# Attention stage: where the statistics of the four residual tiles of a row of blocks are taken

## The chip, the cores and the metric

The kernel runs on one core of one Trainium2 chip. The metric is the device time of one execution in microseconds (us), the median of several runs. Everything is float32. The engines are TensorE (PE in the profile; PEld is its weight load), VectorE (DVE), ScalarE (ACT), GpSimd (POOL) and SyncE (SP), which here issues all DMA transfers. Each has a queue of its own and works in the order of that queue; they meet at semaphores.

## The reference

The input is four images of 96x96 tokens with 128 channels. Four blocks follow one another, each with a group norm in front and a residual addition behind:

```python
x = x + _L0_conv_ref(_gn(x), ...)   # shifted, dilated window attention, then a projection
x = x + _L1_conv_ref(_gn(x), ...)   # grouped 3x3 convolution, batch norm, relu
x = x + _L2_conv_ref(_gn(x), ...)   # 1x1 and 3x3 convolutions
x = x + _L3_conv_ref(_gn(x), ...)   # the same with other weights
```

The change lies in the first block. What it must compute, and what the next group norm needs of it:

```python
attn = jnp.einsum('bhnd,bhmd->bhnm', q * SCALE, k)      # 8 heads, windows of 64 tokens
attn = jax.nn.softmax(attn + mask, axis=-1)
out = jnp.einsum('bhnm,bhmd->bhnd', attn, v)
out = out.reshape(Bs * H * W, C) @ W_proj + b_proj      # added to x
m = jnp.mean(g, axis=(1, 2, 4)); s = jnp.var(g, axis=(1, 2, 4))   # group norm of the sum
```

## The kernel before, in words

The image tensor stays in SBUF as `x_res`, channels on the 128 partitions and tokens along the free dimension. The attention stage (`attention_stage`) takes 256 tokens at a time: four windows of 64 tokens that share a 16x16 block of an image. An image has 6 rows of 6 such blocks. So there are 4 x 6 = 24 rows of blocks (`BlockRow`, numbered 0 to 23) with 6 steps each (j = 0 to 5), 144 steps in all. `all_steps` writes for every engine a prologue, the 144 steps and a tail; the program is unrolled, and the order of the work on each engine is the order of these functions.

What an engine does in step n (place j of its row):

- TensorE: scores of block n (L629), values of block n+1 (L614), the turning of the probabilities of block n-1 (L640), projection of block n+2 to q and k (L601), weighting of the values of block n-1 with the turned probabilities (L653), and, in steps 1 to 4 of every row but the first, the output projection of one of the four residual tiles of the row before (`project`, L668).
- VectorE: for each half p of the block the maximum over keys (`reduce_max`, L548) and the difference to it (L551), in the last row of an image (a masked row, r = 5) with a masking `min` (L545) in front; then k's bias and rotation tables for block n+2 (`turn_k`, L529, twice); then, in steps 2 to 5 of every row but the first, `add_projection` (L569 and L572); then for each half the sum of the exponentials (L559) and its reciprocal (L561).
- ScalarE: exponential of each half (L488), copy of the values (L451), two copies of turned probabilities (`turn_back`, L505), q's bias (L459), copies of the attention's output into `at_o` (L471, L474), normalised input of block n+3 (L440).
- GpSimd: k of block n+2 (L397), both halves of the probabilities times the reciprocal sums (L423), the rotation of q (L404, L410).
- SyncE: the spread of k into a block-diagonal form by DMA (L360), and in step 5 the store of the finished tiles of a row (L373).

A residual tile is 384 columns of `x_res`. `add_projection` adds one projected tile and the bias to it and, behind a wait on that very addition, takes the mean and variance of the sum (`bn_stats`). These 96 small results are read only after the stage, by `group_norm_stage` of the next block (L249), behind a barrier of all engines. The projection of the next tile waits for the addition of the tile before (`added`), since both use one bank, `ps_p`. The last four tiles are projected, added and counted in the tail.

Of the kernel before, what the change touches and what calls it, by code (L numbers as in the profile page):

```python
# [30 lines left out]
ROW_STEPS = SIDE // 16  # L31
# [6 lines left out]
TILE = TR * SIDE  # L38
# [48 lines left out]
def wait(eng, sem, n):  # L87

    if not isinstance(n, int) or n > 0:
        eng.wait_ge(sem, n)  # L90
# [187 lines left out]
class BlockRow:  # L278
# [8 lines left out]
    def starts(self, j):  # L287

        return self.first and j == 0

    def ahead(self, j, images):

        n = (self.number * ROW_STEPS + j + 3) % (images * STEPS)
        return n // STEPS, n * QUAD
# [8 lines left out]
def attention_stage(sh, weights, x_dram):  # L303
    nc, B = sh.nc, sh.images
    with ExitStack() as ctx:
# [21 lines left out]
        s = {n: sh.sem(f"at_{n}") for n in (  # L327
            "bv_done", "b_out", "zeroed", "xn", "v", "k",
            "qk", "k_turned", "q_kept", "q_turned",
            "q_r", "k_r", "v_bd", "scores", "limited", "top", "shifted", "exped", "summed", "inv",  # L330
            "normed", "turned", "copied", "pv", "o_buf", "projected", "added",
            "counted", "x_stored")}
# [3 lines left out]
        def all_steps(eng, prologue, step, tail):  # L336


            prologue()
            for b in range(B):  # L340
                for r in range(ROW_STEPS):
                    row = BlockRow(b, r)
                    for j in range(ROW_STEPS):
                        step(row.number * ROW_STEPS + j, j, row)
            tail(BlockRow(B, 0))
# [4 lines left out]
        @block.sync  # L350
        def _(sp):
            sp.wait_ge(s["zeroed"], 5)

            def spread(q, i):

                sp.wait_ge(s["k_r"], q + 1)
                if not is_prologue(q):
                    sp.wait_ge(s["scores"], q - 1)
                for h in range(HEADS // 2):
                    sp.dma_start(k_bd[i][h::HEADS // 2, h, :], k_r[i][h::HEADS // 2, :]).then_inc(kbd_in[i], 16)  # L360

            def prologue():
                spread(0, 0)
                spread(1, 1)

            def store_x(row):

                sp.wait_ge(s["added"], row.number * 4 + 1)
                t = row.tile_before(0)
                run = 3 if row.r == 0 else 4  # L370
                for t, run in ((t, run), (row.tile_before(3), 1))[:5 - run]:
                    at = slice(t * TILE, (t + run) * TILE)
                    sp.dma_start(x_dram[:, at], sh.x[:, at]).then_inc(s["x_stored"], 16)  # L373

            def step(n, j, row):
                spread(n + 2, j % 2)
                if j == ROW_STEPS - 1 and not row.first:
                    store_x(row)

            all_steps(sp, prologue, step, store_x)  # L380
            sp.wait_ge(s["x_stored"], 16 * (B * ROW_STEPS + B))
            sp.wait_ge(kbd_in[0], 64 * (last_step // 2))
            sp.wait_ge(kbd_in[1], 64 * (last_step // 2))
# [132 lines left out]
        @block.vector  # L516
        def _(dve):
            dve.wait_ge(s["bv_done"], 1)
            nc.vector.tensor_tensor(b_out[:, :], ps_p[:, 0:1], bias[:, 5:6], ALU.add).then_inc(s["b_out"], 1)
            dve.sem_inc(s["added"], 1)  # L520
            dve.sem_inc(s["shifted"], 2)

            def turn_k(q):

                dve.wait_ge(s["k"], q + 1)
                wait(dve, s["k_r"], q)
                for m, at in ((2, T_CK), (3, T_SK)):
                    table = tables[:, at:at + WIN].unsqueeze(1).broadcast_to([P, 4, WIN])
                    last = nc.vector.scalar_tensor_tensor(  # L529
                        turn[m][:, :].rearrange("p (w n) -> p w n", w=4),  # L530
                        ps_k[:, (m - 2) * QUAD:(m - 1) * QUAD].rearrange("p (w n) -> p w n", w=4),
                        bias[:, m:m + 1], table, ALU.add, ALU.mult)
                last.then_inc(s["k_turned"], 1)

            def step(n, j, row):
                i = j % 2
                dve.wait_ge(s["scores"], n + 1)
                for p in range(2):
                    src = ps_s[:, :, QUAD * p:QUAD * (p + 1)].rearrange("p b (h m) -> p b h m", m=WIN)
                    out = prob[i][p][:, :, :].rearrange("p (b h) m -> p b h m", b=2)  # L540
                    split = [P, 2, HEADS // 2, WIN]
                    dve.wait_ge(s["turned"], n * 2 + p + 1)
                    if row.masked:
                        table = tables[:, T_LIM:T_LIM + WIN].unsqueeze(1).unsqueeze(1).broadcast_to(split)
                        nc.vector.tensor_tensor(out, src, table, ALU.min).then_inc(s["limited"], 1)  # L545
                        src = out
                        dve.wait_ge(s["limited"], row.b * (2 * ROW_STEPS) + 2 * j + p + 1)
                    nc.vector.reduce_max(top[p][:, :].rearrange("p (b h) -> p b h", b=2), src, AX.X)\  # L548
                        .then_inc(s["top"], 1)
                    dve.wait_ge(s["top"], 2 * n + p + 1)  # L550
                    nc.vector.tensor_tensor(  # L551
                        out, src, top[p][:, :].rearrange("p (b h) -> p b h", b=2).unsqueeze(3).broadcast_to(split),
                        ALU.subtract).then_inc(s["shifted"], 1)
                turn_k(n + 2)
                if j >= 2 and not row.first:
                    add_projection(row, j - 2)
                for p in range(2):
                    dve.wait_ge(s["exped"], 2 * n + p + 1)
                    nc.vector.reduce_sum(total[p][:, :], prob[i][p][:, :, :], AX.X).then_inc(s["summed"], 1)  # L559
                    dve.wait_ge(s["summed"], 2 * n + p + 1)  # L560
                    nc.vector.reciprocal(inv[i][p][:, :], total[p][:, :]).then_inc(s["inv"], 1)  # L561

            def add_projection(row, i):

                t = row.tile_before(i)
                p = row.number * 4 - 4 + i
                dve.wait_ge(s["projected"], p + 2)
                xt = sh.x[:, bass.ds(t * TILE, TILE)]
                nc.vector.scalar_tensor_tensor(xt, ps_p[:, 0:TILE], b_out[:, 0:1], xt,  # L569
                                               ALU.add, ALU.add).then_inc(s["added"], 1)  # L570
                dve.wait_ge(s["added"], p + 2)
                nc.vector.bn_stats(sh.stats[:, bass.ds(t * 6, 6)], xt).then_inc(s["counted"], 1)  # L572

            def tail(row):
                for i in range(4):
                    add_projection(row, i)

            def prologue():
                turn_k(0)
                turn_k(1)  # L580

            all_steps(dve, prologue, step, tail)

        @block.tensor
        def _(pe):
# [60 lines left out]
            def weigh(n, k):  # L646
                pe.wait_ge(s["copied"], n * 2 + 4)
                ahead = min(n + 3, B * STEPS + 1) if isinstance(n, int) else n + 3
                pe.wait_ge(s["v_bd"], ahead)
                pe.wait_ge(s["o_buf"], n + 1)  # L650
                for wdw in range(4):
                    for hp in range(4):
                        last = nc.tensor.matmul(  # L653
                            ps_o[32 * hp:32 * (hp + 1), WIN * wdw:WIN * (wdw + 1)], v_bd[k][:, wdw, hp, :],
                            prob_t[wdw // 2][:, hp, WIN * (wdw % 2):WIN * (wdw % 2 + 1)],
                            start=True, stop=True)
                last.then_inc(s["pv"], 1)
# [1125 lines left out]
```

## Time and profile before

| | |
|---|---|
| median of 3 runs | 2324.82 us (2323.87 to 2324.83) |
| the profiled execution | 2317.36 us, its span 2315.6 us |
| mean granted TensorE clock | 0.962 of full speed |
| busy over the span | PE 87%, PEld 46%, DVE 73%, ACT 50%, POOL 46% |
| attention stage | from about 90 us to about 1068 us of the span |

The span is the time from the first to the last instruction in the trace; the execution's own time is 1.8 us longer. The profile was taken in one execution, the median over others. Busy shares are averages over all stages; the attention stage is a little over 40% of the span, and only there anything is moved.

### The profile page before, as it was taken

The page shows a single profiled execution, that of the slowest core. Times are in us where ns is not written, and L with a number is a line of the kernel's source. Part 1 is how long each engine was busy: PE and PEld are TensorE (multiplying, and loading weights), DVE is VectorE, ACT ScalarE, POOL GpSimd, SP SyncE. Part 2 cuts the span into 40 slices and gives each one's busy share as a digit, 9 for nine tenths or more (in the row PEclk, how much of TensorE's full clock was granted, in tenths as well). Part 3 has the DMA queues.
Part 4 walks back from the last instruction along what each step waited for, and adds up shares of the span by engine and source line. Part 5 has one row for each costly group of instructions (what it writes and reads, how often), then busy time and mean ns, then how long its engine had stood idle before and what let it go on. Part 6 is the DMA issues. An engine that isn't in the chain of part 4 may idle for free. (4 is left out here: it accounts for less than half of the span.)

```text
span 2315.6 us, 72190 instructions
## 1 busy us (share of the span) xinstructions
PE 2016.2 (87%) x29330; PEld 1068.7 (46%) x29330; DVE 1700.2 (73%) x3482; ACT 1150.2 (50%) x2577; POOL 1060.1 (46%) x1228
## 2 busy tenths in 40 slices
PE   5699889997999799986999279888999999999996
PEld 5455555554555455543566023333444433333332
DVE  5698999899888989893333788887776665566653
ACT  5576666765666566662223345444443433333330
POOL 0477777776777677765910364332222211111100
PEclk9899999999999999997999599999999999999997
DMA  7211101111111011101444777775444443444444
GB/s 269 85 37 37 49 34 36 50 36 47 36 50 36 33 50 36 51 33 57 103 102 104 273 268 228 212 238 160 128 130 141 139 119 101 122 123 125 123 102 110
DMA packets 225593, 243.72 MB, mean 105 GB/s; under 512 B 125680, under 2 KB 192496, under 8 KB 225264
## 3 DMA queue, kind: packets, MB, share of 16 engines
q1 hardware_dynamic: 225264, 239.10, 34.4%
q8 instruction: 235, 3.85, 0.7%
q14 instruction: 94, 0.77, 0.1%
HBM read 92.45 MB, written 89.65 MB: 79 GB/s over the span
## 5 line engine op out<-in xcount | busy, mean ns | idle before, releaser
L1235 POOL TENSOR_SCALAR l_x<-l_x,l_scale,l_shift 128x384 f32<-128x384 f32 x192 | 149.9, 781 | 597.0 <-PE banks L1653 590.5
L423 POOL TENSOR_TENSOR at_prob<-at_prob,at_inv 128x512 f32<-128x512 f32 x288 | 294.2, 1042 | 116.7 <-DVE at_inv L561 111.5
L488 ACT ACTIVATE at_prob<-at_prob 128x512 f32<-128x512 f32 x288 | 182.0, 632 | 306.8 <-DVE at_prob L551 306.7
L1611 PE MATMUL banks<-l_a,l_taps 128*32 128x384 f32 x3456 | 313.1, 493 | 19.6 <-ACT l_r L1307 19.6
L1626 PE MATMUL banks<-l_above,l_taps 128*32 128x384 f32 x1728 | 307.4, 489 | 4.5 <-issue 3.7
L1626 PE MATMUL banks<-l_below,l_taps 128*32 128x384 f32 x1728 | 306.1, 489 | 0.0
L1318 ACT ACTIVATE l_above<-l_below 96x384 f32<-96x384 f32 x144 | 75.5, 524 | 438.2 <-DVE l_below L1497 225.9
L601 PE MATMUL banks<-at_xn,at_w 128*64 128x256 f32 x2336 | 287.6, 389 | 3.2 <-ACT at_xn L440 3.2
L1483 DVE COPY l_old<-l_a 32x384 f32<-32x384 f32 x576 | 242.7, 421 | 11.4
L640 PE MATMUL banks<-const,at_prob 128*128 128x128 f32 x1152 | 184.6, 287 | 52.3 <-POOL at_prob L423 50.9
L404 POOL TENSOR_TENSOR at_turn<-at_turn,at_tables 128x256 f32<-128x256 f32 x292 | 215.4, 759 | 1.7 <-ACT at_turn L459 1.7
L1611 PEld LDWEIGHTS banks<-l_a,l_taps 128*32 128x32 f32 x3456 | 119.9, 110 | 192.0 <-issue 192.0
L1497 DVE SCALAR_TENSOR_TENSOR l_below<-banks,p_b,l_old 128x384 f32<-128x384 f32 x144 | 88.9, 617 | 159.7 <-PE banks L1626 155.3
L601 PEld LDWEIGHTS banks<-at_xn,at_w 128*64 128x64 f32 x2336 | 156.2, 138 | 92.6 <-issue 27.9
L918 PE MATMUL banks<-x_res,c_w 32*32 32x475 f32 (+3 forms) x5760 | 181.7, 554 | 7.6 <-issue 7.4
L559 DVE TENSOR_REDUCE at_total<-at_prob 128x8 f32<-128x512 f32 x288 | 187.8, 652 | 0.0
L1626 PEld LDWEIGHTS banks<-l_above,l_taps 128*32 128x32 f32 x1728 | 109.4, 110 | 169.3 <-issue 165.7
L548 DVE TENSOR_REDUCE at_top<-banks 128x8 f32<-128x512 f32 x240 | 163.7, 682 | 24.6 <-PE banks L629 24.1
L1653 PE MATMUL banks<-l_x,l_m_b 128*32 128x384 f32 x1536 | 168.2, 507 | 12.1 <-ACT l_a L1294 11.6
L551 DVE TENSOR_TENSOR at_prob<-banks,at_top 128x512 f32<-128x512 f32 x240 | 165.9, 691 | 8.2
L1664 PE MATMUL banks<-l_rows,p_m 128*32 128x384 f32 x1536 | 168.6, 508 | 3.8 <-DVE l_x L1464 3.8
L640 PEld LDWEIGHTS banks<-const,at_prob 128*128 128x128 f32 x1152 | 121.9, 141 | 92.1 <-POOL at_prob L423 83.8
(162 smaller groups left out, 3555.0 us busy)
## 6 DMA issues: line engine op xcount, KB each, us to landing
l_x<-both SPq DMA_DIRECT2D x48, 768.0 KB, 4.5
l_rows<-l_r SPq DMA_DIRECT2D x768, 48.0 KB, 2.0
l_work<-both SPq DMA_DIRECT2D x36, 768.0 KB, 5.6
at_k_bd<-at_k SPq DMA_DIRECT2D x584, 32.0 KB, 1.8
load_raw<-in_x SPq DMA_DIRECT2D x36, 512.0 KB, 4.4
both<-l_x SPq DMA_DIRECT2D x24, 768.0 KB, 3.8
out<-l_x SPq DMA_DIRECT2D x24, 768.0 KB, 4.5
both<-x_res SPq DMA_DIRECT2D x20, 768.0 KB, 3.5
```

Source lines behind the costliest of these rows:

```text
L404: last = nc.gpsimd.tensor_tensor(grid, grid, tables[:, at:at + WIN].unsqueeze(1).broadcast_to([P, 4, WIN]), ALU.mult)
L423: nc.gpsimd.tensor_tensor(prob[i][p][:, :, :], prob[i][p][:, :, :], inv[i][p][:, :].unsqueeze(2).broadcast_to([P, HEADS, WIN]), ALU.mult). ...
L488: nc.scalar.activation(prob[j % 2][p][:, :, :], prob[j % 2][p][:, :, :], ACT.Exp).then_inc(s["exped"], 1)
L559: nc.vector.reduce_sum(total[p][:, :], prob[i][p][:, :, :], AX.X).then_inc(s["summed"], 1)
L601: last = nc.tensor.matmul(out[part, :], w[:, m * P + P // 2 * half:m * P + P // 2 * (half + 1)], xn[i][:, :], start=True, stop=True)
L640: last = nc.tensor.transpose(ps_t[p][:, hp * P:(hp + 1) * P], prob[i][p][:, 2 * hp:2 * hp + 2, :].rearrange("p h m -> p (h m)"), sh.const[ ...
L918: last = nc.tensor.matmul(out[:, r0:r1, c0:c1], w[quarter(r), dy + 1, dx + 1, :], image[quarter(r), top + r0 + dy:top + r1 + dy, c0 + dx:c ...
L1483: last = nc.vector.tensor_copy(grid(old[q][block_rows(i), k % OLD_RING[q], :]), a[block_rows(q), k % A_RING, 1 + i:1 + i + 3 * TR + 1:TR, ...
L1611: last = nc.tensor.matmul(grid(acc(k)[block_rows(c), :]), e[kind_of(k)][:, dy + 1, dx, :], a[:, k % A_RING, rows_, dx:dx + SIDE], start=(d ...
L1626: last = nc.tensor.matmul(grid(acc(k)[block_rows(c), :]), d[kind_of(k)][:, i, dx, block_rows(c)], of[i][:, groups(k), dx:dx + SIDE], start ...
L1653: last = nc.tensor.matmul(ps_a[block_rows(c), :], m1_b[:, column(k), block_rows(c)], x_tile(t), start=True, stop=True)
L1664: last = nc.tensor.matmul(grid(ps_f[block_rows(c), :]), m3[:, kind_of(k), block_rows(c)], rows[:, k % ROWS_RING, i:i + TR, :], start=True, ...
```

## The change

In steps 2 to 5 of a row VectorE only adds the projected tile. The statistics of that row's four tiles are taken in the first two steps of the next row, two in each, at the same place of the step (behind `turn_k`, ahead of the sums). Row 1 therefore takes none, and the tail takes eight: four of the row before, one behind each addition, and the last four in a row at the end.

```diff
+    def previous(self):
+
+        return BlockRow((self.number - 1) // ROW_STEPS, (self.number - 1) % ROW_STEPS)
...
                 if j >= 2 and not row.first:
                     add_projection(row, j - 2)
+                if j < 2 and row.number >= 2:
+                    for t in (2 * j, 2 * j + 1):
+                        count_tile(row.previous(), t)
                 for p in range(2):
                     dve.wait_ge(s["exped"], 2 * n + p + 1)
...
                 nc.vector.scalar_tensor_tensor(xt, ps_p[:, 0:TILE], b_out[:, 0:1], xt,
                                                ALU.add, ALU.add).then_inc(s["added"], 1)
-                dve.wait_ge(s["added"], p + 2)
+
+            def count_tile(row, i):
+
+                t = row.tile_before(i)
+                xt = sh.x[:, bass.ds(t * TILE, TILE)]
+                dve.wait_ge(s["added"], row.number * 4 - 2 + i)
                 nc.vector.bn_stats(sh.stats[:, bass.ds(t * 6, 6)], xt).then_inc(s["counted"], 1)
 
             def tail(row):
                 for i in range(4):
                     add_projection(row, i)
+                    count_tile(row.previous(), i)
+                for i in range(4):
+                    count_tile(row, i)
```

Two places of VectorE's order show it. In the changed file the lines stand lower: L533 is the old L529, L576 the old L569 (addition), L584 the old L572 (statistics), L566 and L568 the old L559 and L561 (sums and reciprocals), L552 and L555 the old L548 and L551.

The first place is VectorE in a step from 2 to 5 of an ordinary row, from `turn_k` to the last reciprocal; at_total0 and at_total1 belong to the two halves. Before:

```order
L529 SCALAR_TENSOR_TENSOR at_turn2<-banks,at_bias,at_tables 128x256
L529 SCALAR_TENSOR_TENSOR at_turn3<-banks,at_bias,at_tables 128x256
L569 SCALAR_TENSOR_TENSOR x_res<-banks,at_b_out,x_res 128x384
L572 BN_STATS stats<-x_res 128x6
L559 TENSOR_REDUCE at_total0<-at_prob10 128x8
L561 RECIPROCAL at_inv10<-at_total0 128x8
L559 TENSOR_REDUCE at_total1<-at_prob11 128x8
L561 RECIPROCAL at_inv11<-at_total1 128x8
```

The same place in the changed kernel:

```order
L533 SCALAR_TENSOR_TENSOR at_turn2<-banks,at_bias,at_tables 128x256
L533 SCALAR_TENSOR_TENSOR at_turn3<-banks,at_bias,at_tables 128x256
L576 SCALAR_TENSOR_TENSOR x_res<-banks,at_b_out,x_res 128x384
L566 TENSOR_REDUCE at_total0<-at_prob10 128x8
L568 RECIPROCAL at_inv10<-at_total0 128x8
L566 TENSOR_REDUCE at_total1<-at_prob11 128x8
L568 RECIPROCAL at_inv11<-at_total1 128x8
```

The statistics are gone from between the addition and the first sum; nothing else of the step moved.

The second place is VectorE in step 0 (and, alike, in step 1) of a row from row 2 on. Before:

```order
L548 TENSOR_REDUCE at_top1<-banks 128x8
L551 TENSOR_TENSOR at_prob01<-banks,at_top1 128x512
L529 SCALAR_TENSOR_TENSOR at_turn2<-banks,at_bias,at_tables 128x256
L529 SCALAR_TENSOR_TENSOR at_turn3<-banks,at_bias,at_tables 128x256
L559 TENSOR_REDUCE at_total0<-at_prob00 128x8
L561 RECIPROCAL at_inv00<-at_total0 128x8
```

And in the changed kernel:

```order
L552 TENSOR_REDUCE at_top1<-banks 128x8
L555 TENSOR_TENSOR at_prob01<-banks,at_top1 128x512
L533 SCALAR_TENSOR_TENSOR at_turn2<-banks,at_bias,at_tables 128x256
L533 SCALAR_TENSOR_TENSOR at_turn3<-banks,at_bias,at_tables 128x256
L584 BN_STATS stats<-x_res 128x6 x2
L566 TENSOR_REDUCE at_total0<-at_prob00 128x8
```

Two statistics of the row before now stand between `turn_k` and the first sum.

## Rows read from the trace of the kernel before

**Rows 1.** Waits from 110 to 1060 us: who waited for whom, total, times, longest

```profile
PE banks L640 <- POOL at_prob L423: 49.3, 111, 2.8
PE banks L653 <- ACT at_prob_t L505: 42.7, 65, 1.7
PE banks L668 <- DVE x_res L569: 6.0, 14, 0.8
```

**Rows 2.** Timeline of row 14, TensorE, L601: start us, us, engine, line, operation

```profile
649.61 1.95 PE L601 MATMUL banks<-at_xn,at_w 128*64 128x256 f32 x16
...
655.21 1.95 PE L601 MATMUL banks<-at_xn,at_w 128*64 128x256 f32 x16
...
661.23 1.95 PE L601 MATMUL banks<-at_xn,at_w 128*64 128x256 f32 x16
...
667.95 1.95 PE L601 MATMUL banks<-at_xn,at_w 128*64 128x256 f32 x16
...
674.67 1.95 PE L601 MATMUL banks<-at_xn,at_w 128*64 128x256 f32 x16
...
688.10 1.95 PE L601 MATMUL banks<-at_xn,at_w 128*64 128x256 f32 x16
```

**Rows 3.** Timeline of row 14, TensorE, from step 1 to step 2

```profile
657.13 0.65 PE L653 MATMUL banks<-at_prob_t,at_v_bd 128*32 128x64 f32 x32
...
657.72 0.91 PE L668 MATMUL banks<-at_o,at_w 128*128 128x384 f32 x2
...
658.56 1.09 PE L629 MATMUL banks<-at_k_bd,at_q 64*64 64x256 f32 x16
...
663.62 0.65 PE L653 MATMUL banks<-at_prob_t,at_v_bd 128*32 128x64 f32 x32 [0.45 <-ACT at_prob_t L505]
```

**Rows 4.** Timeline of row 14, VectorE, steps 1 to 3

```profile
656.35 0.87 DVE L529 SCALAR_TENSOR_TENSOR at_turn<-banks,at_bias,at_tables 128x256 f32<-128x256 f32 x2 [0.37 <-PE banks L601]
...
657.14 0.68 DVE L559 TENSOR_REDUCE at_total<-at_prob 128x8 f32<-128x512 f32 x1
...
659.72 0.69 DVE L548 TENSOR_REDUCE at_top<-banks 128x8 f32<-128x512 f32 x1 [0.88 <-PE banks L629]
...
669.09 0.87 DVE L529 SCALAR_TENSOR_TENSOR at_turn<-banks,at_bias,at_tables 128x256 f32<-128x256 f32 x2
...
669.88 0.61 DVE L569 SCALAR_TENSOR_TENSOR x_res<-banks,at_b_out,x_res 128x384 f32<-128x384 f32 x1
...
670.52 0.56 DVE L572 BATCH_NORM_STATS2 stats<-x_res 128x6 f32<-128x384 f32 x1
...
671.00 0.67 DVE L559 TENSOR_REDUCE at_total<-at_prob 128x8 f32<-128x512 f32 x1
```

**Rows 5.** Timeline, VectorE, pairs of 384-column statistics in later stages

```profile
1361.24 0.99 DVE L1393 BATCH_NORM_STATS2 stats<-l_work 128x6 f32<-128x384 f32 x2
1176.49 1.12 DVE L881 BATCH_NORM_STATS2 stats<-c_y 128x6 f32<-128x384 f32 x2 [4.90 <-ACT c_y L861]
```

**Rows 6.** Timeline of masked row 17, VectorE, steps 0 to 3; TensorE's L668

```profile
763.01 0.65 DVE L545 TENSOR_TENSOR at_prob<-banks,at_tables 128x512 f32<-128x512 f32 x1
770.03 0.65 DVE L545 TENSOR_TENSOR at_prob<-banks,at_tables 128x512 f32<-128x512 f32 x1
777.75 0.69 DVE L545 TENSOR_TENSOR at_prob<-banks,at_tables 128x512 f32<-128x512 f32 x1 [0.62 <-PE banks L629]
785.88 0.69 DVE L545 TENSOR_TENSOR at_prob<-banks,at_tables 128x512 f32<-128x512 f32 x1
783.90 0.89 PE L668 MATMUL banks<-at_o,at_w 128*128 128x384 f32 x2 [0.37 <-DVE x_res L569]
```

**Rows 7.** End of the stage: timeline, SyncE's waits, its queue at L305

```profile
1064.59 0.56 DVE L572 BATCH_NORM_STATS2 stats<-x_res 128x6 f32<-128x384 f32 x1
SPq L305 <- DMA both<-x_res: 2.4, 1, 2.4
L305 SPq COMPARE_BRANCH  x1: 38/38/38, 1067.9 to 1067.9; - x1
```

## The prediction

> **What bounds the kernel now.** I read the waits of the attention stage first, then one row of blocks in the timeline, engine by engine, since no engine there is busy all the time. In [rows 1] the reader sees that TensorE waits 49.3 us for GpSimd's normalised probabilities (L423 before L640) and 42.7 us for ScalarE's copies of the turned ones (L505 before L653), and 6.0 us for VectorE's residual addition. So two loops through several engines share the pace, and VectorE is in both. I call a step by its j (0 to 5) in its row.
>
> The first is the loop of the sums: TensorE's input projection (L601), VectorE's turn of k (L529), the sums (L559), GpSimd's normalisation, TensorE's turn of the probabilities (L640), the next L601. From L601 to L529 it is 1.14 us (655.21 to 656.35), to L559 another 0.79 (656.35 to 657.14), to the next L601 another 3.67 (671.00 to 674.67): 5.60, which is the distance of the first two starts of L601 in [rows 2]. In steps 2 to 5 addition and statistics stand between L529 and L559, which are then 1.91 apart (669.09 to 671.00 in [rows 4]), 1.12 more: 5.60 + 1.12 = 6.72, the distance from 667.95 to 674.67.
>
> The second is the loop of the softmax: scores (L629), VectorE's L548 and L551, exponential, copies of v and of the turned probabilities on ScalarE, L653, the residual projection (L668) in steps 1 to 4, next scores. From one L653 to the next it takes 6.49 with L668 (657.13 to 663.62 in [rows 3]), and 0.84 less without it (657.72 to 658.56), 5.65. No statistic stands in it.
>
> The starts of L601 over a row are 5.60, 6.02, 6.72 and 6.72 apart, then 13.43 for two more, 38.49 in all (649.61 to 688.10 in [rows 2]). 5.60 and the four of 6.72 are the loop of the sums; 6.02 is TensorE's own work between L653 and L601 with nothing waited for. 15 of the stage's 24 rows run like this one. Four are masked and longer ([rows 6]), three follow a masked one, row 0 has neither additions nor statistics, and row 1 comes behind row 0.
>
> **The change part by part.** 96 statistics are removed from behind the additions and 96 added elsewhere: none in row 1, four in each of rows 2 to 23 as two pairs (steps 0 and 1), eight in the tail. No DMA and no other engine's instruction moves. Steps 2 to 5 keep the addition. The wait on the addition just issued goes; the new waits on additions of a row ago were met long before.
>
> Cost of an addition alone: with the wait the statistic starts 0.64 after the addition, 0.03 behind its end (669.88, 0.61 long, to 670.52). Instructions with no wait on each other start before the end of the one in front: the statistic is 0.56 long and L559 starts 0.48 behind it, the two L529 are 0.87 long and L569 starts after 0.79. So an addition alone should add 0.61 - 0.08 = 0.53, at most 0.64. VectorE then gives back 1.12 - 0.53 = 0.59 in each of four steps.
>
> The Trainium skill says otherwise (VectorE: DVE Perf Modes, "The DRAIN you can't avoid"): the next operation starts only when the pipe is empty, and a semaphore between two operations costs nothing. By that the addition stays at 0.64 and the sum below would end 2.4 us higher (0.11 in each of 22 rows), at 2326.6; the same section allows an earlier start where nothing holds the next one, and the overlaps of 0.08 in [rows 4] fit that.
>
> Cost of a pair: two such statistics back to back take 0.99 from first start to last end where nothing paces them, and 1.12 where ScalarE's tiles may pace them ([rows 5]). Less 0.08 of overlap with what follows, a pair adds 0.91 to 1.04; with starts 0.47 apart twice it is 0.94, which I take, as the 0.99 row is the same instruction without a pacing neighbour. What covers it: nothing in the loop of the sums. Behind the pair in VectorE's queue stand both L559, and for them wait L423, L640, L601. So steps 0 and 1 go from 5.60 to 6.54 in that loop. It is late exactly where it had been early.
>
> An ordinary row after, counted from the scores of step 0, with the starts of L601 carried on by whichever bound comes last (sums loop 5.60 + extra; softmax loop; scores to L601 2.67, 658.56 to 661.23). Steps 0 to 1 and 1 to 2: 6.53 each, the loop of the sums. 2 to 3: the loop of the sums would give 6.13, but the residual projection waits for the addition issued in the same step and puts the scores a little later: 6.18. 3 to 4 and 4 to 5: 6.49, the softmax loop. 5 to 0: 5.60 + 0.53 = 6.13, with what the softmax loop has left over 6.15. Sum 38.37, against 38.49: 0.12 less. Steps 2 to 5 give 0.54 + 0.23 + 0.22 + 0.57 = 1.56, steps 0 and 1 take back 0.93 + 0.51 = 1.44. Over 15 rows: -1.8 us. Row 1 sheds its statistics and takes no pairs, but the softmax loop, which already sets its first steps, leaves it only -0.2.
>
> Masked rows: steps 0 and 1 are 7.02 and 7.72 by the starts of L545 in [rows 6] (VectorE without a gap; then 0.62 waiting for scores), the later ones 8.13. With the pair steps 0 and 1 are 7.02 + 0.94 = 7.96 each. In steps 2 to 4 VectorE's own work falls to 7.02 + 0.53 = 7.55, but nothing is gained: L668 already waits 0.37 for that step's addition (783.90), the scores for L668, the next L545 (785.88) for the scores, and the addition does not move. Step 5 has no L668 and falls to 7.55. Sum: +0.94 + 0.24 - 0.58 = +0.6, three times: +1.8 (two thirds of it show in the row behind). In each of them VectorE enters about 1.0 earlier against TensorE than before, as the step in front has no pair and no statistic, and the row behind starts with that much less; for the fourth, behind which comes the tail, it is a gain: +0.6 - 1.0 = -0.4.
>
> Tail: the first four statistics lie in VectorE's waits for L668. Five in a row stand at the end where one stood, 4 x 0.47 = 1.9 us later than 1065.15. SyncE waits 2.4 us for the last store, goes on at 1067.9 ([rows 7]), and the barrier needs it. The statistics end at about 1067.0: nothing, with 0.9 us of cover; without the store they would cost their 1.9.
>
> Sum: -1.8 - 0.2 + 1.8 - 0.4 = -0.6 us. The profiled execution took 2317.4 (span 2315.6), so it would be 2316.8; the median of the runs is 7.4 above that execution, and I take the difference over: 2324.8 - 0.6 = 2324.2.
>
> **The rivals.** (1) VectorE's own time decides throughout, and the row follows what it sheds: 4 x 0.11 for the additions without a wait, 0.44 a row, 22 rows, -9.7 us: 2315. For it: VectorE is the busiest engine in masked rows. Against: its waits of up to 0.88 in an ordinary row ([rows 4]). Chance 0.12.
>
> (2) The pairs are hidden: steps 0 and 1 have gaps, and the row falls to what the softmax loop allows, 2 x 5.65 + 4 x 6.49 = 37.26, 1.22 less; over 19 unmasked rows about -23, with some of the masked -25 us: 2300. For it: 0.88 of idle time before L548 in step 2, nearly a pair. Against: the wait of 0.88 lies behind the sums, and what is late are the sums. It would need GpSimd's and TensorE's part of the loop to have slack, and 5.60 is met to the hundredth. Chance 0.09.
>
> (3) Slower: VectorE's instructions do not overlap in the new places, so the pair adds 2 x 0.56 = 1.12 and the addition 0.64. The pair stands in the sums' loop twice a row: (2 x 0.18 + 0.11) x 22 = +10.3, in all +9.7: 2334.5. It decides from an excess of 0.24 us a row, a pair of 1.06 say. For it: the 1.12 row. Against: the 0.99 row. Chance 0.15. The empty pipe of the skill's section named above, if it held for the pair too, would act in this way.
>
> **How the numbers follow.** My forecast (bounds balance) has 0.64. Its own range comes from a pair of 0.91 to 1.04 and an addition of 0.53 to 0.64: 22 x (-0.06) to 22 x (2 x 0.10 + 0.11) beside the sum, 2323 to 2331. A measurement of this kernel can tell about 0.2% from no change, 4.6 us. Of the 0.64, 0.60 lie within that, 0.03 above, 0.01 below. Faster: 0.12 + 0.09 + 0.01 = 0.22. Slower: 0.15 + 0.03 = 0.18. The range of 8 in 10 reaches from rival (1) to short of rival (3)'s full price: 2315 to 2333; it leaves out rival (2) and the dear half of (3).
>
> **What the next profile would show.** L601 starts 6.53, 6.53, 6.2, 6.5, 6.5 and 6.15 apart in an ordinary row; L559 0.94 later behind L529 in steps 0 and 1 and GpSimd's L423 with it; 0.53 for the addition alone; more idle time of VectorE before L545 and L548 in steps 2 to 5, above all 0.6 before L545 in masked steps 3 to 5; masked rows not shorter; the stage's last store, not its last statistic, before the barrier. Wrong would make me a pair that costs another time than 0.94, L601 in steps 1 and 2 no later though L559 is, or a masked row in which L668 no longer waits for the addition.

## The result and the profile after

The changed kernel takes 2314.51 us (median of 6 runs, 2308.01 to 2318.48) against 2324.82 us before (6 runs, 2323.45 to 2326.91): a ratio of 0.9953 with a 95% interval of 0.9936 to 0.9969, 7 to 15 us less. I had forecast 2324.2 in a range of 2315 to 2333, and "no change" as the likeliest. The change makes the kernel faster, by less than half a per cent, and my sum did not see where.

The profiled execution has a span of 2306.1 us. The attention stage, from the first scores to the next group norm's L249, is found in both traces with the windows view (us, then busy time and instruction count of each engine). Before:

```profile
94.60:1069.00 974.40, 863.20 (x12868) 530.08 (x12864) 873.04 (x1680) 643.99 (x1639) 714.97 (x867) 0.99 0.12 41
```

After:

```profile
95.40:1061.20 965.80, 852.43 (x12864) 529.91 (x12864) 855.08 (x1681) 644.87 (x1639) 717.14 (x867) 0.99 0.12 41
```

The stage lost 974.4 - 965.8 = 8.6 us, nearly all of the 9.5 between the spans. What TensorE waits for, over the whole stage in both. Before (94.6 to 1069.0 us; [rows 1] is a slightly shorter stretch):

```profile
PE banks L640 <- POOL at_prob L423: 50.9, 114, 2.8
PE banks L653 <- ACT at_prob_t L505: 42.7, 65, 1.7
PE banks L668 <- DVE x_res L569: 6.8, 15, 0.8
```

After (95.4 to 1061.2 us; L655 is the old L640, L668 the old L653, L683 the old L668):

```profile
PE banks L655 <- POOL at_prob L427: 39.0, 96, 2.2
PE banks L668 <- ACT at_prob_t L509: 55.0, 85, 1.2
PE banks L683 <- DVE x_res L576: 7.0, 16, 0.8
```

Waits for GpSimd, which stand for the loop of the sums, fell by 12 us, and waits for ScalarE, which stand for the softmax loop, grew by 12: that fits a bound which moves from the one loop to the other. An ordinary row in the timeline, row 14, TensorE's L616 (the old L601), against [rows 2]:

```profile
644.97 1.95 PE L616 MATMUL banks<-at_xn,at_w 128*64 128x256 f32 x16
651.49 1.95 PE L616 MATMUL banks<-at_xn,at_w 128*64 128x256 f32 x16
658.01 1.95 PE L616 MATMUL banks<-at_xn,at_w 128*64 128x256 f32 x16
664.17 1.95 PE L616 MATMUL banks<-at_xn,at_w 128*64 128x256 f32 x16
670.66 1.95 PE L616 MATMUL banks<-at_xn,at_w 128*64 128x256 f32 x16
677.15 1.95 PE L616 MATMUL banks<-at_xn,at_w 128*64 128x256 f32 x16
```

The starts are 6.52, 6.52, 6.16, 6.49 and 6.49 apart, where the prediction had 6.53, 6.53, 6.18, 6.49 and 6.49. VectorE in the same row, a pair (step 0) and an addition alone (step 2), against [rows 4] (L584 statistics, L576 addition, L566 sums):

```profile
646.90 1.01 DVE L584 BATCH_NORM_STATS2 stats<-x_res 128x6 f32<-128x384 f32 x2
647.82 0.67 DVE L566 TENSOR_REDUCE at_total<-at_prob 128x8 f32<-128x512 f32 x1
...
659.93 0.61 DVE L576 SCALAR_TENSOR_TENSOR x_res<-banks,at_b_out,x_res 128x384 f32<-128x384 f32 x1
...
660.46 0.68 DVE L566 TENSOR_REDUCE at_total<-at_prob 128x8 f32<-128x512 f32 x1
```

The pair costs 0.92 to the next start, the addition 0.53. So ordinary rows are as forecast: 38.32 us. The masked rows are not. From the scores of step 0 to those of the next row they take 45.56 us (756.78 to 802.34 in row 17) instead of 47.05, where the forecast had 0.2 more (the other 0.4 of its 0.6 in the row behind). The place is the first difference to the maximum (L551 before, L555 after). The timeline of a masked step 3, GpSimd and VectorE, before:

```profile
787.25 1.87 POOL L404 TENSOR_TENSOR at_turn<-at_turn,at_tables 128x256 f32<-128x256 f32 x2
787.32 1.21 DVE L551 TENSOR_TENSOR at_prob<-at_prob,at_top 128x512 f32<-128x512 f32 x1
```

And after:

```profile
781.90 0.69 DVE L549 TENSOR_TENSOR at_prob<-banks,at_tables 128x512 f32<-128x512 f32 x1 [0.51 <-PE banks L644]
...
782.68 1.94 POOL L408 TENSOR_TENSOR at_turn<-at_turn,at_tables 128x256 f32<-128x256 f32 x2
783.34 0.69 DVE L555 TENSOR_TENSOR at_prob<-at_prob,at_top 128x512 f32<-128x512 f32 x1
```

The same instruction takes 0.52 us less. Before, it starts 0.07 behind the first of GpSimd's two L404 and is recorded as long; after, it starts 0.66 behind it and is short. GpSimd's pair is long in both (1.87 and 1.94, while it takes 1.42 where nothing is in the way). Of the 48 instructions of this kind in masked steps, 24 (each first one) took 1.07 to 1.25 us before; after, 12 do, those of steps 0 to 2. The shortest, the median and the longest in ns, before and after:

```profile
L551 DVE TENSOR_TENSOR at_prob<-at_prob,at_top x48: 691/880/1247, 284.4 to 1045.8; 128x512 f32<-128x512 f32 x48
L555 DVE TENSOR_TENSOR at_prob<-at_prob,at_top x48: 691/692/1252, 283.6 to 1038.5; 128x512 f32<-128x512 f32 x48
```

The end of the stage after, against [rows 7]:

```profile
1056.61 2.39 DVE L584 BATCH_NORM_STATS2 stats<-x_res 128x6 f32<-128x384 f32 x5
L309 SPq COMPARE_BRANCH  x1: 38/38/38, 1060.0 to 1060.0; - x1
```

The five statistics end at 1059.0, and SyncE goes on at 1060.0: they are covered with 1.0 to spare, forecast 0.9.

### The profile page after: what moved, and what is told of

Its sections match the earlier page's. It is cut to its first block and busy times, and to the rows that moved or that the text cites. A ratio compares the mean times of both kernels' runs of the same rounds, so it can differ in the third digit from the quotient of the medians.

```text
span 2306.1 us, 72190 instructions
## 1 busy us (share of the span) xinstructions
PE 2006.6 (87%) x29330; PEld 1071.3 (46%) x29330; DVE 1680.3 (73%) x3482; ACT 1151.6 (50%) x2577; POOL 1063.5 (46%) x1228
## 5 line engine op out<-in xcount | busy, mean ns | idle before, releaser
L616 PE MATMUL banks<-at_xn,at_w 128*64 128x256 f32 x2336 | 287.6, 389 | 3.2 <-ACT at_xn L444 3.2
L655 PE MATMUL banks<-const,at_prob 128*128 128x128 f32 x1152 | 173.9, 284 | 39.9 <-POOL at_prob L427 39.0
L616 PEld LDWEIGHTS banks<-at_xn,at_w 128*64 128x64 f32 x2336 | 156.2, 138 | 92.5 <-issue 27.9
L552 DVE TENSOR_REDUCE at_top<-banks 128x8 f32<-128x512 f32 x240 | 163.7, 682 | 45.2 <-PE banks L644 44.9
L566 DVE TENSOR_REDUCE at_total<-at_prob 128x8 f32<-128x512 f32 x288 | 188.3, 654 | 0.0
L933 PE MATMUL banks<-x_res,c_w 32*32 32x475 f32 (+4 forms) x5760 | 181.7, 556 | 6.5 <-issue 6.2
L555 DVE TENSOR_TENSOR at_prob<-banks,at_top 128x512 f32<-128x512 f32 x240 | 166.0, 692 | 8.2
L1309 ACT ACTIVATE l_a<-banks,l_bias 128x384 f32<-128x384 f32 x192 | 111.9, 583 | 103.1 <-PE banks L1668 100.6
```

Source lines behind the costliest of these rows:

```text
L616: last = nc.tensor.matmul(out[part, :], w[:, m * P + P // 2 * half:m * P + P // 2 * (half + 1)], xn[i][:, :], start=True, stop=True)
L655: last = nc.tensor.transpose(ps_t[p][:, hp * P:(hp + 1) * P], prob[i][p][:, 2 * hp:2 * hp + 2, :].rearrange("p h m -> p (h m)"), sh.const[ ...
L933: last = nc.tensor.matmul(out[:, r0:r1, c0:c1], w[quarter(r), dy + 1, dx + 1, :], image[quarter(r), top + r0 + dy:top + r1 + dy, c0 + dx:c ...
```

## The experiments

Two theories. A: in a masked step L551 has two inputs in SBUF (`at_prob` and `at_top`), and where a GpSimd instruction is running it waits for it; the change moved the moment at which it comes. B, rival (1) of the prediction: VectorE's own work decides, so the rows follow what it sheds. The kernel before was measured beside each of the timed versions, and the ratios are to that measurement (median 2324.25 us for the first four, 2324.53 for the last two).

**The change in masked rows only.**

```diff
                     add_projection(row, j - 2)
-                if j < 2 and row.number >= 2:
+                    if not later(row):
+                        count_tile(row, j - 2)
+                if j < 2 and row.number >= 2 and later(row.previous()):
...
+            def later(row):
+                return row.masked
```

> Only the four masked rows put off their statistics (to steps 0 and 1 of the next row, the last to the tail); all other rows take them behind the addition, as before. Theory A (L551 of the first half waits in masked steps for the GpSimd instruction that runs when it comes; without the statistics it comes at another moment): in masked steps 3 to 5 the first L551 takes 0.69 instead of 1.21 us and the steps 7.62 instead of 8.13; masked rows about 1.6 us shorter, the rows behind them about 0.8 longer, in all about -4 us. Theory B (VectorE's own work decides): masked rows shorter by the statistics moved, the rows behind longer by nearly as much, in all -1.8 us, and L551 keeps its 1.21.

2319.34 us, ratio 0.9981 (0.9968 to 0.9993), about -4.4 us, in an interval of -1.6 to -7.4 that just holds B's -1.8 too: the time alone does not decide, the rows do. The later masked rows take 45.50, the rows behind them 39.53 (+0.83). The first masked row, row 5, takes 47.11, and there too the three L555 of steps 3 to 5 are short (0.69); what it has lost is a stretch of lower clock, told in the next section. The timeline of VectorE in row 17, starts of steps 2 and 3:

```profile
778.06 0.69 DVE L549 TENSOR_TENSOR at_prob<-banks,at_tables 128x512 f32<-128x512 f32 x1 [0.62 <-PE banks L649]
779.51 1.19 DVE L555 TENSOR_TENSOR at_prob<-at_prob,at_top 128x512 f32<-128x512 f32 x1
...
786.18 0.69 DVE L549 TENSOR_TENSOR at_prob<-banks,at_tables 128x512 f32<-128x512 f32 x1 [0.51 <-PE banks L649]
787.62 0.69 DVE L555 TENSOR_TENSOR at_prob<-at_prob,at_top 128x512 f32<-128x512 f32 x1
...
793.80 0.69 DVE L549 TENSOR_TENSOR at_prob<-banks,at_tables 128x512 f32<-128x512 f32 x1 [0.51 <-PE banks L649]
```

Step 2 lasts 8.12 (778.06 to 786.18) with an L555 of 1.19, step 3 lasts 7.62 with one of 0.69. VectorE waits 0.51 for the scores at the end of both, so its own work decides in neither: A, not B.

**The change in ordinary rows only.** The file of the run above, with the tail as in the kernel before and

```diff
-                return row.masked
+                return row.r < 4
```

> Only rows r = 0 to 3 of each image put off their statistics, so that masked rows keep before's order entirely and the rows next to them take no pairs. Theory A with the loops of the prediction: 38.32 us instead of 38.48 in rows between two such rows, masked rows as before (47.0), in all -1.5 to -2.5 us. Theory B: 0.44 for each of 15 rows, -7 us.

2323.99 us, ratio 0.9999 (0.9985 to 1.0013). Ordinary rows between two such take 38.32, masked ones 47.05. The row in front of a masked one (r = 4) takes the pairs of the row before and keeps its own statistics: 38.80, 0.32 more, which I had not counted; the row behind a masked one takes 0.17 less. B's -7 us lies outside the interval, A's -1.5 to -2.5 inside; by time alone it cannot be told from nothing, and the rows in front of the last masked one add up to -1.2.

**The masking min written back to PSUM, on the kernel before.** L551 then has one SBUF input only.

```diff
-                        nc.vector.tensor_tensor(out, src, table, ALU.min).then_inc(s["limited"], 1)
-                        src = out
+                        nc.vector.tensor_tensor(src, src, table, ALU.min).then_inc(s["limited"], 1)
```

> The kernel before, with one thing else: the masking min (L545) writes its result back to the PSUM bank, so that L548 and L551 read it from there as in unmasked rows and L551 has one SBUF input (none but the small at_top) instead of two. Theory A: every masked L551 takes 0.69; masked steps are 0.5 shorter, masked rows 47.0 to about 44, in all -12 us. Theory B does not speak of L551: no change by it, since VectorE's count of instructions is the same and only the durations differ; if L545 costs more into PSUM it shows there.

2312.22 us, ratio 0.9952 (0.9934 to 0.9970), -11 us; the stage is 961.8 long, 12.6 less. VectorE in a masked row (L550 is the old L551), and GpSimd's pair:

```profile
760.25 0.67 DVE L545 TENSOR_TENSOR banks<-banks,at_tables 128x512 f32<-128x512 f32 x1
...
761.62 1.42 POOL L404 TENSOR_TENSOR at_turn<-at_turn,at_tables 128x256 f32<-128x256 f32 x2
761.68 0.69 DVE L550 TENSOR_TENSOR at_prob<-banks,at_top 128x512 f32<-128x512 f32 x1
```

It starts 0.06 behind the first L404, as close as before, and neither it nor GpSimd's pair is longer for it. None of the 48 takes over 0.70, the min costs no more into PSUM, and masked rows take 44.03. This edit alone is worth as much as the whole change.

**The same edit of the min on the changed kernel.**

> The changed kernel with the masking min in PSUM. Theory A: the changed kernel already has the short L551 in masked steps 3 to 5, so only steps 0 to 2 gain another 0.5 each: about -6 us against the changed kernel, and the change is worth much less on top of psum_min_before than on before (about -2.5 us, the ordinary rows alone). Theory B: the change is worth the same 9 us with and without it.

2311.20 us, ratio 0.9945 (0.9924 to 0.9966). The stage is 960.7 long: 5.1 less than the changed kernel's, and only 1.2 less than with the PSUM edit alone; 0.7 of it is again a stretch of lower clock in one masked step (row 11). On top of that edit the change is worth about 1 to 2 us of its 8.6. My 2.5 was the gain of the ordinary rows alone: masked rows take 44.14 here, 0.1 more than without the change, and the rows behind them 39.05, 0.34 more. The two gains are largely one and the same, which is not so under B.

**A small filler.** In masked steps 2 to 5 of the changed kernel one more statistic of 96 or 192 columns, into a spare tile, between addition and sums. In steps 3 and 4 it delays GpSimd and not VectorE, which has 0.5 us of idle time before the next L549.

```diff
                     add_projection(row, j - 2)
+                    if row.masked:
+                        nc.vector.bn_stats(spare[:, :], tables[:, 0:96])
```

> The changed kernel with one small instruction more: in masked steps 2 to 5 a statistic of 96 columns of at_tables into a spare tile stands between the addition and the sums, about 0.2 us. VectorE waits 0.5 us for the scores in these steps, so its own work stays covered, but GpSimd's L427 and L408 come later by the filler. Theory A (L555 waits for the GpSimd instruction that is running): in masked steps 3 to 5 the first L555 grows from 0.69 to about 0.9 and the steps from 7.62 to about 7.8. Theory B: the filler is hidden in the 0.5 of idle time, steps stay 7.62 and L555 0.69.

> The same with 192 columns, about 0.28 us. Theory A: the first L555 of masked steps 3 to 5 takes about 1.0, the steps about 7.9. Theory B: as without filler, 7.62 and 0.69.

One execution each (2320.30 and 2319.66 us), read in the trace; the stage is 966.9 and 968.8 long against 965.8 without filler. With 96 columns (L550 the min, L409 GpSimd's pair, L556 the difference), a masked step 3:

```profile
786.06 0.69 DVE L550 TENSOR_TENSOR at_prob<-banks,at_tables 128x512 f32<-128x512 f32 x1 [0.35 <-PE banks L647]
...
787.01 1.87 POOL L409 TENSOR_TENSOR at_turn<-at_turn,at_tables 128x256 f32<-128x256 f32 x2
787.50 0.78 DVE L556 TENSOR_TENSOR at_prob<-at_prob,at_top 128x512 f32<-128x512 f32 x1
```

With 192 columns:

```profile
783.84 0.69 DVE L550 TENSOR_TENSOR at_prob<-banks,at_tables 128x512 f32<-128x512 f32 x1 [0.24 <-PE banks L647]
...
784.89 1.88 POOL L409 TENSOR_TENSOR at_turn<-at_turn,at_tables 128x256 f32<-128x256 f32 x2
785.28 0.88 DVE L556 TENSOR_TENSOR at_prob<-at_prob,at_top 128x512 f32<-128x512 f32 x1
```

VectorE still waits for the scores (0.35, 0.24), so the filler costs it nothing there, and yet L556 grows with it and steps 3 and 4 go from 7.62 to 7.71 and 7.80. Before, with 192 columns, with 96 and without filler, the difference starts 0.07, 0.39, 0.49 and 0.66 us behind GpSimd's first instruction and takes 1.21, 0.88, 0.78 and 0.69: it ends 1.28, 1.27, 1.27 and 1.35 behind that start. So it runs its 0.69 from about 0.58 behind GpSimd's start, or at once if it comes later. A is shown, with a smaller step than I expected, as the changed kernel starts it 0.08 behind the moment at which it would still have had to wait.

**The statistics behind the sums of their own step.** If the sums' loop is the bound and the gap before the next maximum is free, a statistic belongs into that gap.

```diff
                     nc.vector.reciprocal(inv[i][p][:, :], total[p][:, :]).then_inc(s["inv"], 1)
+                if j >= 2 and not row.first:
+                    count_tile(row, j - 2)
```

> The kernel before with each statistic moved behind the sums and reciprocals of its own step, where VectorE waits for the next scores once the statistic is out of the sums' loop. By the loops: an ordinary row is 4 x 6.49 + 2 x 5.65 = 37.26 instead of 38.48, as row 1 of the changed kernel; masked rows lose about 2 us with the short L551; in all -25 to -30 us, about 2297. Theory B (VectorE's own work decides): only the wait behind the addition goes, -9.7 us.

Ratio 0.9892 (0.9877 to 0.9907), 2299.36 us. An ordinary row takes 37.59, 0.9 less than before, and not the 37.26 that I expected: its step 0 takes 5.99 instead of 5.65. Step 5 has no L668, so the gap behind its sums is too small for the statistic. Row 1, which has no statistic in the step in front of it, takes 37.25. VectorE at the statistic (L579) of step 5 of row 13 and at that of step 2 of row 14:

```profile
636.68 0.51 DVE L579 BATCH_NORM_STATS2 stats<-x_res 128x6 f32<-128x384 f32 x1
637.11 0.67 DVE L548 TENSOR_REDUCE at_top<-banks 128x8 f32<-128x512 f32 x1
...
654.81 0.51 DVE L579 BATCH_NORM_STATS2 stats<-x_res 128x6 f32<-128x384 f32 x1
...
655.72 0.69 DVE L548 TENSOR_REDUCE at_top<-banks 128x8 f32<-128x512 f32 x1 [0.40 <-PE banks L637]
```

Behind the second statistic L548 still waits 0.40 for the scores, so that statistic is free; behind the one of step 5 L548 follows at once.

**The same with the edit of the min as well** (the two diffs together).

> The same with the masking min written back to PSUM. Theory A: masked steps shorter by another 0.5 where L551 still waits (steps 0 to 2), -4 to -8 us against behind_sums. Theory B: no more than behind_sums.

Ratio 0.9869 (0.9851 to 0.9887), 2293.69 us, the best of all: 31 us less than before and about 20 less than the changed kernel. Its stage is 943.8 long, 6.5 less than without the PSUM edit. But 2.8 of these are stretches of lower clock in two masked rows of `behind_sums` (row 11 takes 45.81 there, the others 44.40), so the edit is worth 3.7 here, a little less than the 4 to 8 that I expected: a masked row goes from 44.40 to 43.36. Steps 1 and 2 each give 0.5, and step 0 only 0.1, since its L551 had been short already (0.80).

## Why the prediction was wrong, by its own steps

- **What bounds an ordinary row: right.** The two loops gave 38.37 for a row that takes 38.32; the pair (0.94 forecast, 0.92 measured), the addition alone (0.53, 0.53) and each distance of L601 hold to 0.02. 15 rows give 15 x 0.16 = 2.4 us against my 1.8. Row 1 gave 0.15 of the 0.2.
- **The tail: right.** The store covers the five statistics with 1.0 us.
- **Masked rows: the step that failed.** I wrote that in steps 2 to 4 "nothing is gained", because L668 waits for that step's addition and the next L545 for the scores. This chain does bind: L549 waits 0.51 for the scores after the change. But L551 stands in the chain too, and I kept its duration of before, which was no property of the instruction: 0.52 of it was a wait for GpSimd. When VectorE's statistic left, the sums and with them GpSimd came 0.59 earlier against L551, which now finds GpSimd's first instruction far enough on. So steps 3 and 4 last 8.13 - 0.51 = 7.62 where I had 8.13. Step 5, in which VectorE waits for nothing, lasts 7.03 (797.14 to 804.17) where I had 7.55:

```profile
797.14 0.69 DVE L549 TENSOR_TENSOR at_prob<-banks,at_tables 128x512 f32<-128x512 f32 x1 [0.50 <-PE banks L644]
...
804.17 0.65 DVE L552 TENSOR_REDUCE at_top<-banks 128x8 f32<-128x512 f32 x1
```

- With the three short L551 a masked row and the row behind it take 1.1 less together (45.56 - 47.05 + 39.05 - 38.70), where I had 0.6 more: three times 0.5, and 0.1 in step 0, whose L555 takes 1.14 instead of 1.25; the fourth, with the tail, takes 2.0 less, where I had 0.4. That is 3 x 1.7 + 1.6 = 6.7 us missing from my sum of -0.6.
- **The rest of the 8.6** are the 0.6 by which the ordinary rows gave more than I had, and 0.7 that the change has no part in. In one masked step of the profiled execution before (row 11, which takes 47.72 and not 47.05) the granted clock of TensorE is 0.50, the 1.2 GHz level, from 544.5 to 547.9. TensorE had waited 1.67 and 0.36 us in the step in front, as it does in masked rows without such a stretch. The clock is the third figure from the end in the first line; the scores of L629 take 1.94 us in it instead of 1.09:

```profile
544.50:547.90 3.40, 3.40 (x35) 2.21 (x32) 2.53 (x7) 0.03 (x1) 3.01 (x4) 0.50 0.14 41
544.35 1.94 PE L629 MATMUL banks<-at_k_bd,at_q 64*64 64x256 f32 x16
```

  The changed kernel's trace has no such stretch in its masked rows. Each of the odd rows above has one, with 0.50 granted (row 5 of `masked_only`, row 11 of `psum_min_after`, rows 11 and 23 of `behind_sums`), and so have rows 17 and 23 of `ordinary_only`. It comes in some of the traces and not in others, and costs 0.7 to 1.6 us each time.
- **Rival (1)** named nearly the right time, 2315, for the wrong reason, which is luck. Where VectorE's own work would have to decide, it waits (0.51 and 0.50 behind masked steps 2 to 4), and `ordinary_only` excludes its -7.
- **Rival (2)**, hidden statistics, is not what this change does; its time comes about when they stand behind the sums, 2299.36 against the 2300 that I worked out. That the two agree so closely is chance: the ordinary rows fall less than I had for it (37.59, not 37.26), and masked rows of 44.40 instead of 47.05 make up for it. **Rival (3)** is excluded by the pair's 0.92.
- **Rules of the Trainium skill.** The one on the empty pipe, which the prediction names, would leave an addition at 0.64: the trace has 0.53. The rule that I should have weighed is another. The Trainium skill (SBUF — State Buffer, "SBUF: two separate sides") says that VectorE and GpSimd share one pair of SBUF interfaces, that whichever starts first holds it for the whole instruction, and that a VectorE instruction with two SBUF inputs needs it against a GpSimd instruction that reads SBUF. The traces agree: 1.21 with two SBUF inputs behind GpSimd's start, 0.69 with one, and GpSimd's pair stretched from 1.42 to 1.94 where VectorE starts ahead of its second instruction. One detail differs: the difference goes on 0.58 behind the start of a GpSimd instruction that is recorded with 0.73, not at its recorded end.

The time of the whole has a part that no version touches. Span less attention stage is 1340 to 1344 us in four of the ten traces (before, after, masked_only, behind_sums_psum) and 1349 to 1352 in the other six. A single execution can so be 10 us off another of the same stage; the profiled execution before was one of the short ones, which is part of its 7.4 below the median. Inside the stage the rows of one kind agree to a few hundredths of a us from trace to trace, but for the stretches of lower clock, and the verdicts above rest on the rows and on the intervals. What makes the other stages fall into two groups stays open.

## What to carry to other kernels

Read the duration of an instruction in its place: where one form shows two durations (0.69 and 1.21 here), the longer holds a wait that the profile does not show as idle time, and a change that shifts another engine can give it back or add it. Look for VectorE instructions with two SBUF inputs beside a busy GpSimd; letting the masking min write back to PSUM, so that the difference reads its large input there, gave 11 us for one line. And ask of a moved instruction not which step has room but which side of the loop it stands on: here the same statistic costs its full time ahead of the sums in the steps that the sums bound, and behind them only 0.34 us a row (37.59 against 37.25), all of it in the one step without L668.

## What the runs showed of the hardware that was not expected

- A 128x512 difference of VectorE with two SBUF inputs slips in between two GpSimd instructions that follow one another (787.25, 787.94) and holds the second back; VectorE loses up to 0.56 us by such a meeting (1.25 instead of 0.69), GpSimd's pair 0.52.
- The statistic of 384 columns takes 0.56 us behind the addition whose result it reads and 0.51 behind the reciprocals, with the same input and output.
